# Attention and mixture of experts: GpSimd's weight splits held behind the unit tables, a piece shared with ScalarE, and the narrow blocks begun with the last expert

**Profile.** How to read it: one execution, slowest core, us unless ns; L and a number is a source line. 1 busy time by engine, 2 the same in 40 slices (tenths; PEclk the granted TensorE clock), 3 DMA queues, 4 the chain that set the end, 5 groups by cost and what they waited for, 6 DMA issues and landing times. The chain is left out here.

```text
span 1260.8 us, 29132 instructions
## 1 busy us (share of the span) xinstructions
PE 1190.0 (94%) x10676; PEld 1014.0 (80%) x10676; DVE 936.2 (74%) x1720; ACT 681.3 (54%) x1074; POOL 463.6 (37%) x376
## 2 busy tenths in 40 slices
PE   1899999999999999999999988869999999999996
PEld 1788888888888888888888877658888888866664
DVE  4879999999999999999999998673333553344442
ACT  2746566666666666566666657434434334444552
POOL 3600004203303311320330234789989500560486
PEclk7999999999999999999999999999999999999998
DMA  9601022022121212220220113637655224561478
GB/s 312 226 14 56 9 52 77 23 64 69 41 63 52 61 43 52 63 68 26 70 83 11 36 43 102 163 109 183 176 148 143 68 77 102 122 110 39 77 140 188
DMA packets 159222, 112.27 MB, mean 89 GB/s; under 512 B 70768, under 2 KB 152944, under 8 KB 159088
## 3 DMA queue, kind: packets, MB, share of 16 engines
q1 hardware_dynamic: 133008, 64.92, 19.9%
q0 software_dynamic: 16256, 36.19, 11.7%
q10 hardware_dynamic: 9824, 9.31, 2.3%
HBM read 59.85 MB, written 37.03 MB: 77 GB/s over the span
## 5 line engine op out<-in xcount | busy, mean ns | idle before, releaser
L861 PE MATMUL ps_out<-val_hi,p_hi 128*128 128x257 f16 x1024 | 282.3, 276 | 5.2 <-DVE x_io L1349 4.1
L861 PE MATMUL ps_out<-val_hi,p_lo 128*128 128x257 f16 x1024 | 280.1, 274 | 0.0
L834 PE MATMUL ps_scores<-qT_hi,kT_lo 128*128 128x256 f16 x1024 | 279.1, 273 | 0.0
L834 PE MATMUL ps_scores<-qT_lo,kT_hi 128*128 128x256 f16 x1024 | 279.1, 273 | 0.0
L834 PE MATMUL ps_scores<-qT_hi,kT_hi 128*128 128x256 f16 x1024 | 279.0, 272 | 0.0
L861 PE MATMUL ps_out<-val_lo,p_hi 128*128 128x256 f16 x1024 | 278.6, 272 | 0.0
L1639 DVE SCALAR_TENSOR_TENSOR ps_ab<-act_a,ps_ab 128x256 f32<-128x256 f32 x213 | 91.3, 429 | 241.4 <-ACT act_a L1189 241.2
L1138 ACT ACTIVATE e_sb<-t_sb,scales 128x1024 f32<-128x1024 f32 x128 | 146.9, 1148 | 170.9 <-DVE t_sb L1484 170.8
L940 PE MATMUL ps_ab<-xs_both,w_both 128*128 128x256 f16 x1800 | 222.9, 274 | 2.1 <-issue 1.3
L621 POOL TENSOR_SCALAR rstd<-mv 128x2 f32<-128x2 f32 x16 | 14.8, 922 | 557.1 <-DVE mv L1362 557.1
L1189 ACT ACTIVATE act_a<-ps_ab 128x256 f32<-128x256 f32 x213 | 81.8, 384 | 226.4 <-PE ps_ab L940 182.0
(11 more groups left out here) (234 smaller groups left out, 1848.7 us busy)
## 6 DMA issues: line engine op xcount, KB each, us to landing
stage<-in_w_t POOLq DMA_DIRECT2D x24, 768.0 KB, 5.5
stage<-in_adj SPq DMA_DIRECT2D x64, 256.0 KB, 2.8
ys_d<-zero SPq DMA_DIRECT2D x7, 1152.0 KB, 11.8
ys_d<-y_sb ACTq DMA_DIRECT2D x25, 256.0 KB
t_sb<-in_x SPq DMA_DIRECT2D x8, 512.0 KB, 8.0
x_io<-in_x SPq DMA_DIRECT2D x16, 256.0 KB, 3.5
x_d<-x_io SPq DMA_DIRECT2D x16, 256.0 KB, 2.2
ys_d<-y_sb ACTq DMA_DIRECT2D x21, 128.0 KB
```

The source lines that it names most:

```text
L834: last = pe.matmul(ps_s[n % 2][:, s, :], kT[a][:, c, kt * P:(kt + 1) * P], q_t[w][:, r, c, :], start=(i == 0), stop=(i == len(terms) - 1))
L861: last = pe.matmul(ps_o[q][:, 0:width], (p_hi, p_lo)[a][:, slot, s * QB + q * P:s * QB + (q + 1) * P], val[w][:, kt, 0:width], start=(g == ...
```

**Old kernel.**

- median of three runs: 1264.25 us
- the profiled execution: 1262.93 us, span 1260.8 us
- TensorE busy: 1190.0 us, 94% of the span
- VectorE, ScalarE, GpSimd busy: 936.2, 681.3, 463.6 us
- mean granted TensorE clock: 0.983
- 820 to 840 us: TensorE busy 12.32 of 20 us, VectorE 16.78, GpSimd 16.45
- 1100 to 1240 us: TensorE busy 140.0 of 140 us
- 1240 to 1261 us: TensorE busy 8.24 of 21 us as the page counts it, GpSimd 12.58
- one narrow unit on TensorE: 0.67 + 1.97 + 3.88 us

**Computes.**

```python
# x: 4096 x 256, adj: 4096 x 4096 (bool), 8 experts, H = 768, the best 2 experts of each token
def attention(x, adj):                       # _layernorm(x) goes in
    q, k, v = x @ Wq.T, x @ Wk.T, x @ Wv.T
    mask = adj.T
    attn = softmax(where(mask, q @ k.T, -1e30))
    return where(mask, attn, 0) @ v

def experts(x):                              # _layernorm of the sum goes in
    weights, indices = top_k(x @ gate_w.T, 2)
    weights = softmax(weights)
    combine = zeros(N, 8).at[arange(N)[:, None], indices].add(weights)
    for e in range(8):
        h = silu(x @ w1[e].T) * (x @ w3[e].T)
        out += combine[:, e:e + 1] * (h @ w2[e].T)

x = x + attention(layernorm(x), adj)
x = x + experts(layernorm(x))
```

**Change tried.** GpSimd waits for the tables after its last scatter before it goes on to the second of the 24 pieces. For that second piece ScalarE makes the high half and the scaled weights, in two passes during the second wide unit, and GpSimd only subtracts. The tables are computed in three portions instead of five. The narrow units go through the experts in the order 7, 0, 1, ... 6. The sums go low 0, low 1, high 0, low 2, high 1 and so on; of the last two parts the order is low 6, high 5, high 6, low 7, high 7.

```diff
@@ gpsimd: piece(i)
                 pool.wait_ge(s_stage[i % STAGES], 16 * (i // STAGES + 1))
-                split(staged(i, k), e, k)
+                if i == 1:
+                    pool.wait_ge(s_second_hi, 2)
+                    pool.tensor_tensor(split_form(w_all[1], e, k), staged(i, k), split_form(w_all[0], e, k), ALU.subtract
+                                       ).then_inc(s_split, 1)
+                    splits[0] += 1
+                    pool.wait_ge(s_split, splits[0])
+                else:
+                    split(staged(i, k), e, k)
@@ gpsimd: after the last scatter
             scatter(BLOCKS - 1, 1)
+            pool.wait_ge(s_tables, 1)
             for i in range(1, PIECES):
                 piece(i)
@@ gpsimd: the sums
-            for i in range(PARTS):
+            for i in range(PARTS - 1):
                 low_rows(i)
-            for i in range(PARTS):
-                add_high(i)
+                if i >= 1:
+                    add_high(i - 1)
+            add_high(PARTS - 2)
+            low_rows(PARTS - 1)
+            add_high(PARTS - 1)
@@ scalar: in the second wide block
+                    if b == 1 and hc == 3:
+                        act.wait_ge(s_stage[1], 16)
+                        act.activation(split_form(w_all[0], 0, 1), staged(1, 1), ACT.Copy, scale=W_SCALE
+                                       ).then_inc(s_second_hi, 1)
+                    if b == 1 and hc == 4:
+                        act.wait_ge(s_second_hi, 1)
+                        act.activation(staged(1, 1), staged(1, 1), ACT.Copy, scale=W_SCALE).then_inc(s_second_hi, 1)
@@ vector: the tables
-            table_at = {0: range(0, 7), 1: range(7, 12), 2: range(12, 14), 3: range(14, 17), 4: range(17, 19)}
+            table_at = {0: range(0, 7), 1: range(7, 13), 2: range(13, 19)}
+
+            turned_by_one = ((slice(1, E), slice(0, E - 1)), (slice(0, 1), slice(E - 1, E)))
...
-                    link(dve.scalar_tensor_tensor(limit[:, 1, :], wides, float(WIDE), limit[:, 0, :],
-                                                  ALU.mult, ALU.add))
+                    for to, of in turned_by_one:
+                        dve.tensor_copy(last_row[:, to], next_row[:, of])
+                        last = dve.scalar_tensor_tensor(limit[:, 1, to], wides[:, of], float(WIDE), limit[:, 0, of],
+                                                        ALU.mult, ALU.add)
+                    link(last)
...
-                    link(dve.tensor_scalar(row0f, row0f, next_row[0:1, E - 1:E], None, ALU.min))
+                    of_narrow, row0_narrow = (v[:, WIDES - FIRSTS:NU - FIRSTS] for v in (eidf, row0f))
+                    link(dve.tensor_scalar(each[:, 0:NARROWS, 0], of_narrow, 1.0, float(E * REGION), ALU.is_lt, ALU.mult))
+                    link(dve.scalar_tensor_tensor(row0_narrow, each[:, 0:NARROWS, 0], next_row[0:1, E - 2:E - 1],
+                                                  row0_narrow, ALU.add, ALU.min))
                 if part == 18:
-                    dve.tensor_copy(kept["eid"][:, FIRSTS:NU], eidf)
-                    dve.tensor_copy(kept["row0"][:, FIRSTS:NU], row0f).then_inc(s_tables, 1)
+                    of_narrow = eidf[:, WIDES - FIRSTS:NU - FIRSTS]
+                    dve.tensor_copy(kept["row0"][:, FIRSTS:NU], row0f)
+                    link(dve.tensor_scalar(each[:, 0:NARROWS, 0], of_narrow, 1.0, float(E), ALU.is_lt, ALU.mult))
+                    link(dve.scalar_tensor_tensor(of_narrow, of_narrow, -1.0, each[:, 0:NARROWS, 0], ALU.add, ALU.add))
+                    dve.tensor_copy(kept["eid"][:, FIRSTS:NU], eidf).then_inc(s_tables, 1)
```

More of the change, by code:

```diff
@@ L241, in scratch @@
             return piece
-        rest_w, full, full_end, wides, rest_n, narrows, ones_e = (scratch(E) for _ in range(7))
+        rest_w, full, full_end, wides, last_row, rest_n, narrows, ones_e = (scratch(E) for _ in range(8))
         limit, wide_end, narrow_end, shift = (kept[name] for name in ("limit", "wide_end", "narrow_end", "shift"))
@@ L395, in layer @@
         y_at, eid, row0 = (kept[name] for name in ("y_at", "eid", "row0"))
+        by_expert = sb("by_expert", [P, 3, E], fp32)
+        narrow_first, limit_n, shift_n = (by_expert[:, n, :] for n in range(3))
         need_f = sb("need_f", [1, 4, PARTS, E], fp32)
@@ L408, in layer @@
         s_split = sem("b_split")
+        s_second_hi = sem("b_second_hi")
         s_soon = sem("s_soon")
@@ L568, in _ @@
                     sp.wait_ge(s_rows, 1)
-                    sp.wait_ge(s_split, 3 * PIECES)
+                    sp.wait_ge(s_split, 3 * PIECES - 2)
                 if u >= OWN_AT and u - OWN_AT < PARTS:
@@ L1578, in table @@
                                              ALU.mult, ALU.subtract)
-                    link(dve.scalar_tensor_tensor(limit[:, 1, :], wides, float(WIDE), limit[:, 0, :],
-                                                  ALU.mult, ALU.add))
+                    for to, of in turned_by_one:
[3 more added lines that the diff above has]
+                    link(last)
                 if part == 7:
-                    link(dve.tensor_tensor(rest_n, next_row[:, :], limit[:, 1, :], ALU.subtract))
+                    link(dve.tensor_tensor(rest_n, last_row, limit[:, 1, :], ALU.subtract))
                 if part == 8:
@@ L1679, in combine @@
                     dve.tensor_scalar(shift[:, 1, :], shift[:, 1, :], float(FIRSTS * WIDE), None, ALU.add)
-                    link(dve.tensor_scalar(shift[:, 2, :], shift[:, 2, :], float(WIDES * WIDE), None, ALU.add))
+                    for to, of in turned_by_one:
+                        dve.tensor_copy(narrow_first[:, of], narrow_end[:, to])
+                        dve.tensor_copy(limit_n[:, of], limit[:, 1, to])
+                        last = dve.tensor_scalar(shift_n[:, of], shift[:, 2, to], float(WIDES * WIDE), None, ALU.add)
+                    link(last)
                 if i == 1:
-                    link(dve.tensor_tensor(shift[:, 2, :], shift[:, 2, :], shift[:, 1, :], ALU.subtract))
+                    dve.tensor_copy(limit[:, 1, :], limit_n)
+                    link(dve.tensor_tensor(shift[:, 2, :], shift_n, shift[:, 1, :], ALU.subtract))
                     link(dve.tensor_tensor(shift[:, 1, :], shift[:, 1, :], shift[:, 0, :], ALU.subtract))
@@ L1724, in combine @@
                     link(dve.scalar_tensor_tensor(narrow_n, narrow_n, float(WIDES - FIRSTS),
-                                                  in_part(narrow_end[0:1, 0:E]), ALU.add, ALU.add))
+                                                  in_part(narrow_first[0:1, :]), ALU.add, ALU.add))
                 if i == 18:
```

**After the run.** Change in run time: -0.53%.

The changed kernel takes 1257.04 us (median; the kernel before 1264.25), a ratio of 0.9947 with a 95% interval of [0.9931, 0.9963]: 6.7 us, within 2 us either way, are gained. 12 had been forecast. One of its five executions took 1406.12 us at a mean granted clock of 0.844; the ratio goes by the others.

What follows compares the result with a forecast made beforehand. TensorE is busy 94% of its span, so only its gaps and what follows its last matmul can give time: 1264.25 - 7 (tables) - 5 (end) = 1252.25, predicted as 1252.3 us, range 1246.5 to 1258.0.

Steps and rivals of the forecast that it cites:

- the tables: VectorE's unit tables: holding GpSimd off until they are done shrinks TensorE's 8.0 us of gaps there; net gain 7 us.
- the end: After the last narrow unit: last gather about 8.5 us behind the rows instead of 14.7, perhaps 11; net gain 5 us.
- the 1.7 us of half-clock matmuls: TensorE's matmuls after the 3.23 us gap in the table stretch run at half clock, costing some 1.7 us more.
- a shrinking from 13.6 to about 9: VectorE's time in the table stretch, 13.6 us, should fall to about 9 with GpSimd held off.
- the 2 to 3 us that were to be given back: Cost in the table stage of ScalarE's two extra passes, about 1.6 us each, and packing table work into three steps.
- the second term: The kernel's end: with the last expert's units first, the last sums finish nearer the last rows; net 5 us.
- The slow case: Seventh low sum waits late, five 7.4 us groups queue behind it, ScalarE eats half the table gain: about 1269 us; slower 0.04.

**Why the forecast held for the tables and failed for the end.**

**The main cause of the gain is the table stage.** GpSimd held off until the tables are done, ScalarE's share of one piece and the three portions alone, with the narrow units and the sums in the old order, take 1255.96 us against 1263.52 before, and the whole change takes 1257.04 against 1264.25. The forecast gave this half 7 us, and its size was right. TensorE's gaps fall from 9.7 to 4.2 us (the forecast left out one of 1.66 that is in both), the 1.7 us of half-clock matmuls go, and the fourth wide unit begins 7.5 us earlier. Two terms inside it were off. From the subtraction of 14 columns to the last table VectorE took 13.9 us before and takes 4.4 now, where a shrinking from 13.6 to about 9 had been forecast. And of the 2 to 3 us that were to be given back, 2.5 us of gaps do stay, but ScalarE's passes have no part in them: without these passes TensorE's gaps are the same (0.58, 0.39 and 1.57 us). The largest, 1.56, stands behind the last portion of the tables, which has more operations with the new order of the units (with the old order this gap is 0.93). Whether five portions would do better with the wait was not run.

**The wait is what makes it work.** With GpSimd's wait for the tables taken out of the changed kernel the time is 1271.72 us, 14.7 more. A short VectorE operation that meets one of GpSimd's is held until that ends: a subtraction of 14 columns took 3.80 us beside a 3.10 us operation of GpSimd, where it takes 0.17 alone. The Trainium skill says the same in SBUF — State Buffer, Who interferes with whom: an operation of VectorE with two SBUF inputs (beside a GpSimd operation that reads SBUF), or one in a two-port mode, and GpSimd's exclude each other for a whole instruction, and a reduction of VectorE never takes part. The trace agrees: that subtraction has two inputs in SBUF and was held, and a reduction took 0.46 us inside a GpSimd operation of 3.09, no more than alone.

**The shared piece is worth 1 to 2 us.** ScalarE's two passes took 1.49 and 1.50 us; 1.6 had been estimated. With GpSimd splitting that piece alone the kernel takes 1258.95 us, 1.5 us more in the profiled stages and 1.9 in the medians; the intervals of the two ratios to the kernel before overlap. No time is lost at the weights of the fourth unit; what can be located, 0.7 us, is lost 160 us later, where GpSimd's last splits meet VectorE's row-number work. The same meeting costs the changed kernel itself 1.3 us, since all of its units come earlier and the splits do not. The forecast had no term for that.

**The step that failed is the end.** The forecast read rightly that GpSimd's queue of high gathers, full from 1196 us on, set the end of the kernel before. It then said that with the last expert's units first the eighth low sum "starts about one unit (6.5 us) before the end, takes 7.4 us, and the eighth high sum 7.4 more", and it gave the new order 5 us. The order alone brings nothing: 1265.29 us against 1263.52, ratio 1.0013. In the forecast's own measure, the last gather was to end 8.5 us behind the landing of the last needed rows instead of 14.7, some 6 us nearer; counted from the sending of these rows it ended 17.4 us behind both before (1237.66 to 1255.02) and after (1230.47 to 1247.89). The queue did dissolve, and GpSimd then stood idle for 10.19 and 3.14 us. But two waits that the full queue had hidden or kept from arising took its place. The forecast had nothing for either, and their sum is what had been forecast as gain:

- The rows that the eighth low sum waits for landed late. They were sent at 1223.95 us and the sum began at 1230.61, 6.7 us later; a write of this kind had landed in 2.60. The write's first packet moved only 4 us after its sending. The new order finishes six parts' sums early, and a seventh soon after, and SyncE, which stores outputs only behind its last load, sends them in one go from 1216 on. The DMA engines are full until 1230. With five of the stores spread over the narrow units the sum began 3.7 us after the sending, and the kernel took 1253.42 us against 1263.08 before.
- The eighth high sum now stands right behind the eighth low sum, adds to the same rows, and must wait until those gathers have landed: 3.14 us, where 0.30 is the usual distance of two gathers. Before, seven other groups lay between them. With the wait split by tile the distance was 0.30 and the kernel took 1253.47 us, also against 1263.08.

Together they are 3.8 + 2.8 = 6.6 us (each against 2.60 for the landing and 0.30 for the distance of two gathers). With them the last gather ends 6.85 us behind the last matmul, and before it ended 6.78 behind. Some 0.5 of the 3.8 is not the landing: where the landing is on record (6.9, 7.1 and 2.9 us after the sending) the gather that waited for it began 0.75 to 0.8 us later, not 0.30. The forecast took the DMA times of the old schedule, in which both were hidden by the queue or did not occur, and carried them into the new one. The total stayed inside the range (1246.5 to 1258.0) because the range was wide enough for one of its two terms to fail; that is luck and no merit of the second term. The slow case that the forecast named (the last five groups of sums queued 24 us behind the last rows, and half the table gain lost) adds up to 1270 and not to the 1269 given; it did not occur, as the seventh low sum began at 1193.81, 37 us ahead of the eighth.

Three things stay open. The order alone was 0.13% slower than before; its trace has the longer table work with GpSimd's splits across it (a gap of 3.62 us where before had 0.69) and longer waits at the end (7.7 us from the sending to the eighth low sum, and 3.65 ahead of the high one), but no run took the two apart. Why the write's first packet waited 4 us beside the stores is not shown, only that it did not with the stores spread. And the two cures of the end, the wait by tile and the stores spread, were not run together. The event that the profile names as the end of the 3.14 us gap, a write of rows, was shown wrong; that write landed at about the same time.

**What to carry to other kernels.**

When a full queue sets the end, list what each entry would wait for if the queue were empty, landing times included, before taking the queue's length as gain: here two waits, of 3.8 and 2.8 us, stood right behind it. Work that finishes earlier also sends its stores earlier, and if they leave in one burst they hold back the small write that something else waits for; spread them. And keep long GpSimd operations away from chains of short VectorE ones, above all when the chain is packed into few portions: the same three portions were good with the wait and cost 14.7 us without it.

**What the runs showed of the hardware that was not expected.**

- A chain of tiny VectorE operations beside GpSimd's splits pays for what is left of a GpSimd operation again and again: the second half of the tables, with one step of a wide unit in it, needs 4.6 us while GpSimd is quiet (826.25 to 830.88 in the changed kernel) and took 18.9 us without the wait (828.38 to 847.23).
- A 128 KB write sent while a burst of 512 KB stores kept the DMA engines full, mostly at 300 to 390 GB/s, landed 6.9 and 7.1 us after its sending in the two runs where its landing is on record; with the stores spread it took 2.9. The time goes ahead of its first packet, which moved about 4 us after the sending beside the burst and 1.4 with the stores spread, although a store still filled the engines then. Once it moved, it was quick: 141 of 144 packets in 1 us. The Trainium skill, DMA: Bandwidth & Descriptors, Queues, rings and completion order, says that each DMA engine takes its queues in turn, a packet from one and then one from the next. The trace agrees for that one microsecond, in which the write had 38% of the engines' time and the stores 70% (the two overlap); the 4 us before it no run here explains.
- The granted clock of the first 30 us differed between two profiled executions of kernels that are the same there, 0.77 and 1.00, and shifted all that follows by about 1.2 us.
